# Eight weight-mean units on VectorE in the q/k projections, and the x additions one tile per up block on GpSimd's queue

## What was changed

Eight mean units of the down weights leave the output projection. VectorE takes each with one absolute-value reduction at the last tile (tc == 7) of each of the eight q/k column blocks. Their tiles ride in the ring of o_w on GpSimd's queue, which then carries three tiles per column block instead of two. The other 24 mean units start at block 8 of up instead of 4, three for every two blocks. The additions of x move to blocks 2 to 9 of up, one per block, in the order of tiles 4 to 7, 0 to 3; x loads and sum stores go to GpSimd's queue between the loads of the up weights. The first two x loads are issued after tile 16 of the output projection.

```diff
--- before.py
+++ after.py
@@ -118,7 +118,6 @@
     mring = [PV(96 + 8 * i, 128, 2048, F32) for i in range(4)]
     wfix = [PV(32 + 8 * i, 128, 2048, F32) for i in range(8)]
     sink_s = PV(128, 128, 2048, BF16)
-    oring = PV(132, 128, 2048, F32)
     dring = [PV(64 + 8 * i, 128, 2048, F32) for i in range(4)]
 
     def tview(base_kb, nk):
@@ -258,35 +257,12 @@
                 e.wait_ge(S("ow_a"), n - 1)
             e.dma_start(out=ost[n % 2], in_=wo_u[n]).then_inc(S("ow_ld%d" % (n % 2)), 16)
 
-        def load_dn_mean(n):
-            if n == 0:
-                e.wait_ge(S("at_pv"), 32)
-            else:
-                e.wait_ge(S("mean_abs"), 64 + n)
-            e.dma_start(out=oring, in_=wdn_u[n]).then_inc(S("am_ld"), 16)
-
-        for n in range(12):
+        for n in range(16):
             load_wo(n)
-        for n in range(4):
-            load_dn_mean(n)
-        for n in range(12, 16):
-            load_wo(n)
-        for n in range(4, 8):
-            load_dn_mean(n)
-        e.wait_ge(S("o_mm"), 16)
-        for tc in range(NTC + 1):
-            if tc < NTC:
-                if tc >= 2:
-                    e.wait_ge(S("x2_done"), tc - 1)
-                e.dma_start(out=xrd2[tc % 2], in_=x_in[tc * 128:(tc + 1) * 128, :]).then_inc(
-                    S("xr_ld%d" % (tc % 2)), 16)
-            if tc >= 1:
-                e.wait_ge(S("x2_done"), tc)
-                e.dma_start(out=x2_hbm[(tc - 1) * 128:tc * 128, :], in_=y1_t(tc - 1)).then_inc(S("x2_st"), 16)
-        e.wait_ge(S("x2_st"), 16 * NTC)
+        e.wait_ge(S("x2_stA"), 64)
         for n in range(24):
             if n >= 4:
-                e.wait_ge(S("mean_abs"), 72 + n - 3)
+                e.wait_ge(S("mean_abs"), 64 + n - 3)
             e.dma_start(out=dring[n % 4], in_=wdn_u[8 + n]).then_inc(S("dm_ld%d" % (n % 4)), 16)
         e.drain().then_inc(S("end_sp"), 1)
 
@@ -322,20 +298,42 @@
                 e.wait_ge(S("y_done"), tc - 1)
             e.dma_start(out=x_s[b], in_=x_in[tc * 128:(tc + 1) * 128, :]).then_inc(S("x_ld%d" % b), 16)
         e.wait_ge(S("mean_abs"), 48)
-        for n in range(16):
-            if n >= 4:
-                e.wait_ge(S("mean_abs"), 48 + n - 3)
-            e.dma_start(out=mring[n % 4], in_=wo_u[n]).then_inc(S("om_ld%d" % (n % 4)), 16)
+        for r in range(24):
+            w, p = r // 3, r % 3
+            if r >= 4:
+                v, q = (r - 4) // 3, (r - 4) % 3
+                if q < 2:
+                    e.wait_ge(S("mean_abs"), 48 + 2 * v + q + 1)
+                else:
+                    e.wait_ge(S("dn_part"), v + 1)
+            e.dma_start(out=mring[r % 4], in_=wo_u[2 * w + p] if p < 2 else wdn_u[w]).then_inc(
+                S("om_ld%d" % (r % 4)), 16)
         e.wait_ge(S("at_s"), 16)
         for tc in range(NTC):
             e.dma_start(out=y1_t(tc), in_=x_in[tc * 128:(tc + 1) * 128, :]).then_inc(S("y1x_ld%d" % tc), 16)
         e.wait_ge(S("at_pv"), 32)
         e.dma_start(out=fnw_s, in_=fnw_in).then_inc(S("fnw_ld"), 16)
+        e.wait_ge(S("o_mm"), 16)
+
+        def load_x(k):
+            t = (k + 4) % 8
+            e.dma_start(out=xrd2[k % 2], in_=x_in[t * 128:(t + 1) * 128, :]).then_inc(S("xr_ld%d" % (k % 2)), 16)
+
+        for k in range(2):
+            load_x(k)
         e.wait_ge(S("o_mm"), 24)
         for n in range(64):
             if n >= 4:
                 e.wait_ge(S("up_mm"), max(up_pos((n - 4) // 2, n % 2, 0), up_pos((n - 4) // 2, n % 2, 1)) + 1)
             e.dma_start(out=upw[n % 4], in_=wup_u[n]).then_inc(S("up_ld%d" % (n % 4)), 16)
+            if 9 <= n < 25 and n % 2:
+                k = (n - 9) // 2
+                t = (k + 4) % 8
+                e.wait_ge(S("x2_done"), k + 1)
+                e.dma_start(out=x2_hbm[t * 128:(t + 1) * 128, :], in_=y1_t(t)).then_inc(
+                    S("x2_stA" if k < 4 else "x2_stB"), 16)
+                if k + 2 < 8:
+                    load_x(k + 2)
         fence_wait(e, 2)
         for i in range(32):
             w, tc = i // NTC, i % NTC
@@ -647,10 +645,11 @@
         A = Chain(e, S("a_step"))
         e.wait_ge(S("ones"), 5)
 
-        def mean_unit(i, src, sink):
+        def mean_unit(i, src, sink, col=None):
+            col = i if col is None else col
             if i:
                 e.wait_ge(S("mean_abs"), i)
-            e.activation(out=sink, in_=src, func=AF.Abs, accum_out=msum[:, i:i + 1]).then_inc(S("mean_abs"), 1)
+            e.activation(out=sink, in_=src, func=AF.Abs, accum_out=msum[:, col:col + 1]).then_inc(S("mean_abs"), 1)
 
         for i in range(48):
             if i < 40:
@@ -713,8 +712,9 @@
                 round_unit(4 * (w + 1) + (0, 1, 3, 4).index(tc))
             if w < 8 and tc >= 6:
                 n = 2 * w + tc - 6
-                e.wait_ge(S("om_ld%d" % (n % 4)), 16 * (n // 4 + 1))
-                mean_unit(48 + n, mring[n % 4], qscr)
+                r = 3 * w + tc - 6
+                e.wait_ge(S("om_ld%d" % (r % 4)), 16 * (r // 4 + 1))
+                mean_unit(48 + n, mring[r % 4], qscr)
         e.drain().then_inc(S("end_act"), 1)
 
         fence_wait(e, 1)
@@ -750,10 +750,6 @@
             e.activation(out=wo2[w][:, c * 2048:(c + 1) * 2048], in_=ost[n % 2], func=AF.Identity,
                          bias=cNMAG).then_inc(S("ow_a"), 1)
 
-        def dn_mean(n):
-            e.wait_ge(S("am_ld"), 16 * (n + 1))
-            mean_unit(64 + n, oring, oring)
-
         at_exp(0)
         for u in range(16):
             if u < 15:
@@ -764,14 +760,8 @@
                 round_wo((6, 9, 10, 12, 14, 15).index(u))
         ctx_round(6)
         ctx_round(7)
-        for n in range(6, 12):
+        for n in range(6, 16):
             round_wo(n)
-        for n in range(4):
-            dn_mean(n)
-        for n in range(12, 16):
-            round_wo(n)
-        for n in range(4, 8):
-            dn_mean(n)
         for tc in range(NTC + 2):
             if tc < NTC:
                 ssq, rr2 = rnc[tc]
@@ -803,9 +793,9 @@
             e.activation(out=silu_s[th], in_=pm[(j % 2) * 4 + th][:], func=AF.Silu).then_inc(S("up_silu"), 1)
             if j and th:
                 sv_abs(j - 1)
-                while 4 <= j and done < min(24, (6 * (j - 3) + 4) // 5):
+                while done < min(24, 3 * (j - 7) // 2):
                     e.wait_ge(S("dm_ld%d" % (done % 4)), 16 * (done // 4 + 1))
-                    mean_unit(72 + done, dring[done % 4], dring[done % 4])
+                    mean_unit(64 + done, dring[done % 4], dring[done % 4], 72 + done)
                     done += 1
         sv_abs(31)
         e.drain().then_inc(S("end_act"), 1)
@@ -915,7 +905,9 @@
 
         def mean_sum(i):
             name, _, _, c0, c1 = WSPEC[i]
-            e.wait_ge(S("mean_abs"), c1)
+            e.wait_ge(S("mean_abs"), min(c1, 88))
+            if name == "dn":
+                e.wait_ge(S("dn_part"), 8)
             red(csum[name], msum[:, c0:c1], ALU.add).then_inc(S("csum"), 1)
 
         def mean_scale(i, bank):
@@ -1025,6 +1017,10 @@
                 tt(rQ[i % 2][:, :, 1, :], rA[:, :, 1, :], rB[:, :, 0, :], ALU.add).then_inc(S("ropeQ"), 1)
             if w < 11 and tc in (2, 3, 5, 6):
                 clip_unit(4 * (w + 1) + (2, 3, 5, 6).index(tc))
+            if w < 8 and tc == 7:
+                r = 3 * w + 2
+                e.wait_ge(S("om_ld%d" % (r % 4)), 16 * (r // 4 + 1))
+                red(msum[:, 64 + w:65 + w], mring[r % 4], ALU.add, absval=True).then_inc(S("dn_part"), 1)
             if i == 66:
                 mean_sum(1)
                 mean_scale(1, pq)
@@ -1148,9 +1144,10 @@
                 e.tensor_copy(actT[:, 0:8, t, :], pm[1].bitcast(BF16).rearrange("p (k c) -> p k c", k=8)).then_inc(
                     S("rn_cp0"), 1)
 
-        def x2_add(tc):
-            e.wait_ge(S("xr_ld%d" % (tc % 2)), 16 * (tc // 2 + 1))
-            tt(y1_t(tc), y1_t(tc), xrd2[tc % 2], ALU.add).then_inc(S("x2_done"), 1)
+        def x2_add(k):
+            e.wait_ge(S("xr_ld%d" % (k % 2)), 16 * (k // 2 + 1))
+            y1 = y1_t((k + 4) % 8)
+            tt(y1, y1, xrd2[k % 2], ALU.add).then_inc(S("x2_done"), 1)
 
         C(e.memset(ones128, 1.0))
 
@@ -1165,16 +1162,16 @@
         for n, (j, th) in enumerate(up_order):
             sv = sv_t(slot(j))
             if j == 16 and th == 0:
-                e.wait_ge(S("x2_st"), 16 * NTC)
+                e.wait_ge(S("x2_stA"), 64)
+                e.wait_ge(S("x2_stB"), 64)
             if j == 24 and th == 0:
-                e.wait_ge(S("mean_abs"), 96)
+                e.wait_ge(S("mean_abs"), 88)
             e.wait_ge(S("up_silu"), sv_pos(j, th) + 1)
             e.wait_ge(S("up_mm"), up_pos(j, 1, th) + 1)
             tt(sv[:, th * 512:(th + 1) * 512], silu_s[th], pm[(j % 2) * 4 + 2 + th][:], ALU.mult).then_inc(
                 S("up_sv"), 1)
-            if n < 4:
-                x2_add(2 * n)
-                x2_add(2 * n + 1)
+            if 2 <= j < 10 and th:
+                x2_add(j - 2)
```

## The program it belongs to

```python
def _weight_quant(w):                       # one scale for a whole weight matrix
    scale = 1.0 / jnp.maximum(jnp.mean(jnp.abs(w)), 1e-05)
    return jnp.clip(jnp.round(w * scale), -1, 1) / scale

h = rmsnorm(x, attn_norm_w)                 # x here is layernorm(input)
qkv = bitlinear(h, qkv_w)                   # act quant, weight quant, matmul
# rope, softmax over blocks of 256 tokens, attn @ v
x1 = x + bitlinear(ctx, o_w)                # o_w: 2048 x 2048
hn = rmsnorm(x1, ffn_norm_w)
gv = hn @ ffn_up_w.T                        # ffn_up_w: 8192 x 2048, not quantized
gate, val = jnp.split(gv, 2, axis=-1)
attn_out = x1 + bitlinear(silu(gate) * val, ffn_down_w)   # ffn_down_w: 2048 x 4096
x = input + attn_out
x = x + ffn(layernorm(x))                   # second part, gated, ternary weights
```

## Where the time went without the edit

| what | value |
|---|---|
| time, median of 3 | 3261.38 us (3260.61 to 3262.14) |
| profiled execution | 3261.48 us, span 3259.9 us on its slowest core |
| spans of the 8 cores | 3246.0 to 3259.9 us |
| TensorE busy over the span | 2788.0 us (86%) |
| VectorE, ScalarE busy | 1816.4 us (56%), 1563.8 us (48%) |
| 300 to 400 us (q/k) | TensorE 100.00 of 100 us, VectorE 63.91, ScalarE 82.37, DMA share 0.60, 216 GB/s |
| 980 to 1000 us (up) | TensorE 20.00 of 20 us, DMA share 1.03, 293 GB/s |
| 1020 to 1200 us (up) | TensorE 180.00 of 180 us, DMA share 0.67, 159 GB/s |

### Its profile

How to read it: one execution, slowest core, us unless ns; L and a number is a source line. 1 busy time by engine, 2 the same in 40 slices (tenths; PEclk the granted TensorE clock), 3 DMA queues, 4 the chain that set the end, 5 groups by cost and what they waited for, 6 DMA issues and landing times.

```text
span 3259.9 us, 43275 instructions; the slowest of 8 cores (3246.0 to 3259.9 us)
## 1 busy us (share of the span) xinstructions
PE 2788.0 (86%) x15814; PEld 1409.7 (43%) x15814; DVE 1816.4 (56%) x2446; ACT 1563.8 (48%) x1541; POOL 95.5 (3%) x166
## 2 busy tenths in 40 slices
PE   0059999678789999359937999999999999999999
PEld 0024444443334444124424555555555555555554
DVE  4756631782421111676555666666666666556565
ACT  4768884465423331000025666666665665444443
POOL 0000000000000000000100000000000000000000
PEclk9999999679899999679968999999999999999999
DMA  9965541155497754045423333333434334544442
GB/s 306 333 216 215 211 153 38 40 194 188 124 253 197 168 116 78 0 168 194 155 103 139 133 136 137 131 141 130 142 130 141 131 137 137 171 164 168 156 172 100
DMA packets 79585, 500.85 MB, mean 154 GB/s; under 512 B 10256, under 2 KB 11536, under 8 KB 25872
## 3 DMA queue, kind: packets, MB, share of 16 engines
q1 hardware_dynamic: 58096, 403.69, 35.2%
q0 software_dynamic: 21280, 94.38, 11.9%
HBM read 506.43 MB, written 25.17 MB: 163 GB/s over the span
## 4 chain that ended last, share of the span: by engine, by line
PE 78%; DMA 10%; DVE 7%; issue 2%; ACT 2%; SPq 1%; DVEq 0%; ACTq 0%; POOLq 0%
PE pm L605 27%; PE pm L638 14%; PE pm L519 12%; PE pm L400 10%; PE pm L564 6%; PE pm L587 5%; DMA arena<-wq_u 4%; DVE arena L908 2%; DMA arena<-wdn_u 2%; DVE arena L911 2%; DMA arena<-x 2%; DMA arena<-wo_u 1%; DVE arena L905 1%; PE pm L369 1%; DVE arena L904 1%
## 5 line engine op out<-in xcount | busy, mean ns | idle before, releaser
L908 DVE TENSOR_TENSOR arena<-arena 128x2048 bf16<-128x2048 bf16 (+5 forms) x858 | 917.4, 1075 | 152.9 <-DMA arena<-x 51.1
L605 PE MATMUL pm<-arena 128*128 128x512 bf16 x4096 | 906.6, 379 | 0.0
L834 ACT ACTIVATE arena<-arena 128x2048 bf16<-128x2048 f32 x192 | 366.7, 1910 | 581.9 <-DVE arena L908 566.4
L605 PEld LDWEIGHTS pm<-arena 128*128 128x128 bf16 x4096 | 395.9, 98 | 454.3 <-issue 2.2
L519 PE MATMUL pm<-arena 128*128 128x512 bf16 x2048 | 446.9, 381 | 18.5 <-DVE arena L908 16.1
L638 PE MATMUL pm<-arena 128*128 128x512 bf16 x2048 | 452.5, 379 | 0.2 <-issue 0.2
L908 DVE TENSOR_TENSOR arena<-arena,pm 128x512 f32<-128x512 f32 (+1 forms) x350 | 221.4, 681 | 313.6 <-PE pm L519 298.0
L837 ACT ACTIVATE arena<-arena 128x2048 bf16<-128x2048 f32 x192 | 366.5, 1909 | 56.2 <-PE pm L605 30.6
L400 PE MATMUL pm<-arena 128*128 128x512 bf16 x1536 | 344.5, 381 | 10.1 <-DVE arena L905 10.1
L519 PEld LDWEIGHTS pm<-arena 128*128 128x128 bf16 x2048 | 200.8, 98 | 263.3 <-issue 25.5
L905 DVE TENSOR_SCALAR arena<-pm 128x128 bf16<-128x128 f32 (+1 forms) x195 | 56.4, 289 | 435.5 <-PE pm L587 429.8
(11 more groups left out here) (105 smaller groups left out, 1565.4 us busy)
## 6 DMA issues: line engine op xcount, KB each, us to landing
arena<-wgu_u SPq DMA_DIRECT2D x128, 1024.0 KB, 4.9
arena<-wq_u SPq DMA_DIRECT2D x88, 1024.0 KB, 10.4
arena<-wdn_u SPq DMA_DIRECT2D x64, 1024.0 KB, 6.2
arena<-wpr_u SPq DMA_DIRECT2D x64, 1024.0 KB, 5.5
arena<-wup_u POOLq DMA_DIRECT2D x64, 512.0 KB, 6.6
arena<-x POOLq DMA_DIRECT2D x16, 1024.0 KB, 13.5
arena<-wo_u POOLq DMA_DIRECT2D x16, 1024.0 KB, 6.6
arena<-wo_u SPq DMA_DIRECT2D x16, 1024.0 KB, 6.9
```

Source lines behind the costliest of these rows:

```text
L605: mm = e.matmul(pm[o % 5][:], kc(wqg[u % 3])[:, k, :], actT[:, k, th * 4:th * 4 + 4, :].rearrange("p t c -> p (t c)"), start=k == 0, stop= ...
L834: e.activation(out=wab[n % 2], in_=stg[n % 2], func=AF.Abs).then_inc(S("tw_abs"), 1)
L908: return e.tensor_tensor(out=out, in0=a, in1=b, op=op)
```

## A guess before measuring

TensorE was taken to bound the kernel in the q/k and up stages, waiting between them from 771 to 944 us for what the change moves. Sum: 3261.4 - 37 - 22 + 1 = about 3203 us, range 3195 to 3220.

## Measured

Run time went down by 1.5%.

| | before | after |
|---|---|---|
| time, median | 3261.76 us (4 runs) | 3214.06 us (4 runs), profiled execution 3214.46 us |
| runs that the ratio uses | 3260.61 to 3263.86 us | three, 3211.42 to 3214.46 us, median 3213.66 us |
| ratio after / before | | 0.985, 95% interval 0.9831 to 0.987 |
| spans of the 8 cores | 3246.0 to 3259.9 us | 3200.4 to 3212.9 us |
| slowest core | core 7 | core 1 |

The time fell by 48 us. Runs in which one die ran its TensorE at a lower clock (after the change one of four, 3430.30 us) are left out of this and all later ratios.

What follows compares the result with a forecast made beforehand.

Steps and rivals of the forecast that it cites:

- The projection term: Output projection: both TensorE halts (12.89 and 19.19 us) and slow matmuls behind them go, 32.1 + 4.6 = about 37 us.
- The cost of the reduction on VectorE: q/k stage: a 2.29 us reduction in a tile where VectorE idles 1.45 us costs 0 to 3 us in all.
- A rival: q/k stage: VectorE waits for its tile, 3 us per q/k block (24); with x delays 3267 us; slower given 0.03.
- The up term: Start of up: one x tile per block, loaded two blocks ahead, removes nearly all halts and slow matmuls, about 22 us.
- The rival that was named: Up stage: x loads and stores delay up weights, 5 us per x block (40); with q/k waits 3267 us; slower given 0.03.
- the 1 us set aside for the reduction: q/k stage: the amount the forecast sum added for VectorE's reductions, from a price of 0 to 3 us in all.

## Afterwards

### Why the prediction was right, and where a step missed

**What the time fell by, and why.** The kernel went from 3261.8 to 3214.1 us. The main cause is that eight mean units (each loads 1 MB of down weights and sums their absolute values) left the output projection, where they delayed ScalarE's rounding of the last projection weights and its squares for the norm, so that TensorE stood still for 12.9 and 19.2 us on the slowest core. With this part of the change alone the time fell by 1.0% (interval 0.8 to 1.2), 32 us. The x additions alone (VectorE adds one tile of the input x per block of up, over eight blocks, where it had added two behind each of the first four products) gave 0.4% (0.2 to 0.7), 13 us.

Most of the delay that led to the second halt was not ScalarE's work but its waits for the units' loads, each of which could start only when the mean before it had freed their one buffer. The chain of waits of the kernel before, core 7, 797 to 831 us:

```profile
797.11 2.00 ACT arena L653 x2
799.17 5.70 DMA arena<-wdn_u
805.00 2.01 ACT arena L653 x2
807.08 12.76 DMA arena<-wdn_u
819.97 2.01 ACT arena L653 x2
822.05 6.71 DMA arena<-wdn_u
```

Four means take some 8 us of this stretch and three loads 25 us. No run kept the units in place with more buffers, so how much that alone would have won stays open.

**The projection term (37 us forecast): right.** The forecast was made of the two halts, 32.1 us, plus 4.6 us in which matmuls behind them ran slowly. On core 7 the first up matmul started at 859.0 us before and 819.1 us after, 39.9 us earlier, of which 1.8 us had been won before the projection started (702.2 and 700.4 us); 38.1 us are the projection's. The lower clock behind a halt is seen in the trace before, core 7: the granted clock, the third number from the end of the row, was 0.53 on average from 820 to 840 us, where most of the 19.2 us halt lies, near the 1.2 GHz level (0.5), and the one projection tile behind it took 5.63 instead of 3.62 us.

```profile
820.00:840.00 20.00, 3.93 (x22) 2.56 (x23) 6.43 (x5) 11.89 (x17) 0.00 (x0) 0.53 0.56 180
```

**The cost of the reduction on VectorE (0 to 3 us forecast): right, at its lower end.** 2.28 us of VectorE work came into a tile where it idled 1.45 us, eight times. The q/k/v tiles of core 7 spanned 348.0 us before and 348.4 us after, and no core lost more than 1.1 us. A rival had 3 us per column block; the trace shows no new wait of TensorE there.

**The up term (22 us forecast): the step that failed.** It took the x additions to remove nearly all the halts at the start of up, at no cost. The halts behind the first products vanished as forecast. But on core 7 the up stage, first to last matmul started, shrank only from 466.5 to 455.1 us, 11.4 us, and on core 1 from 468.8 to 458.0 us. The prediction put 152 GB/s of x traffic beside 76 GB/s of up weights in one queue, found the sum "under the 293 GB/s seen", and so put waits for up weights at nothing. Two things are wrong in that. The 293 GB/s came from a stretch with other transfers (980 to 1000 us, down weights beside up weights): with x and up weights alone the DMA engines of the changed kernel were already 0.98 to 1.00 busy at 218 to 234 GB/s (core 1, 880 to 920 us), so the engines had nothing left for a third stream. And the sum left out the down-weight loads, which begin once four sums are stored, while x still runs. Once they were under way (921 to 950 us) the queue that carries both x and up weights had 54% of the engines instead of 92%; the slowest up load took 28.9 us to land; and TensorE waited 10.0 us on the slowest core, plus some 3 us of slower matmuls behind it. The rival that was named, x traffic holding up the up weights in their shared queue, thus came in part: only in the blocks where the second queue was at work, at 10 us of waits in all instead of 5 us per block. The time still fell into the range of 3195 to 3220 us because that left 17 us above the forecast, not because the sum had this wait in it.

**What the wait hangs on.** With the down-weight loads held until all sums were stored, no core waited for up weights and the up loads landed in at most 14.2 us, with the x traffic still in the same queue and the engines 0.99 busy from 920 to 940 us. With x moved to SyncE's queue and the down-weight loads left to begin at the same point, no core waited for them either, with the DMA engines as full as in the changed kernel, and the kernel took 3197 to 3199 us beside 3207 to 3210 us for the changed kernel on the same chip. So neither full engines nor the queue shared with x makes the wait alone, and in the first of these kernels not even the two together: it takes the shared queue and a second queue that draws 46 to 47% of the engines. The Trainium skill, DMA: Bandwidth & Descriptors, section Queues, rings and completion order, says that each DMA engine goes round-robin between the queues that have work, a packet at a time. The traces agree: from 921 to 950 us the two queues of the changed kernel moved 623 and 581 packets (54% and 46% of the engines) in one trace, 682 and 609 packets (53% and 47%) in the other. The kernel before fits less well: its up queue moved 1008 packets beside 1435 of the queue with x from 880 to 935 us, and its loads took 18.1 us in the median. The same page of the Trainium skill, section Issuing engines are not separate DMA queues, says that DMAs run on the same 16 engines, whichever engine started them. The summed rate, 250 to 263 GB/s between 920 and 980 us with either placing of x, agrees.

**The slowest core.** Every size in the forecast was read on core 7, and core 7 itself gained 52.0 us (3259.9 to 3207.9). But the slowest core after is core 1, whose two projection halts had been only 7.5 and 15.3 us before, so it had less to win: it gained 39.2 us and ends 5.0 us behind core 7. The forecast of 3203 us was 11 us too low: in the profiled run about 11 us too much was expected of up and 5 us lie in the change of the slowest core, while 1 us more from the projection, a q/k stage that began 2.7 us earlier in this run and the 1 us set aside for the reduction gave about 5 us back. Which core is slowest is not fixed: in the other two runs counted after the change it was core 1 once (3209.9 us) and core 7 once (3212.1 us).

### What to carry to other kernels

Before moving transfers onto a queue that feeds TensorE, list every stream that will be live in the same blocks, those started by a later semaphore too, and compare with the DMA share of a stretch of the same mixture, not with the best GB/s anywhere. A load that must be on time is best kept in a queue without bulk traffic ahead of it: with x in another queue and spread one tile per block, the engines were full and no up load came late. That is no guarantee: in the kernel before, with the same placing but x and up loads issued in bunches, they took up to 22.7 us and cost TensorE 2.3 us. Loads that go through a single buffer, each waiting for the use of the one before, can cost more than the work they feed: 25 us of loads beside 8 us of means in the chain above. And read a halt on all cores, since the gain of the kernel is set by the core that is slowest afterwards.

### What the runs showed of the hardware

Full DMA engines did not mean a late load. With shares of 0.98 to 1.03 from 920 to 1040 us (core 3) and x in the other queue, the up loads of that run landed in at most 15.7 us on any core; behind 2 MB of x in their own queue, in at most 14.2 us while no second queue was at work in those blocks, and in up to 28.9 us on the slowest core while one was. The queue with x and up weights and the one with down weights moved nearly as many packets each, 623 and 581 in 29 us; up weights beside x in the kernel before moved 1008 to 1435 in 55 us. At a DMA share of 0.98 or more the rate over 20 us ranged from 217 to 324 GB/s in these traces, so a full share names no rate.
